# Six weight products moved from the weights' stage into the normalising stage, and the weights' split interleaved with the product chain

**Profiler page.** One profiled execution on the slowest core, in us unless ns is written; L12 is line 12 of the kernel. 1 busy time (PEld: TensorE's weight loads), 2 busy tenths in 40 slices (PEclk: granted clock), 3 DMA queues, 4 the chain that ended last, 5 costly groups with the idle time before them and its releaser, 6 DMA issues. The chain is left out here.

```text
span 3697.5 us, 81282 instructions
## 1 busy us (share of the span) xinstructions
PE 2845.6 (77%) x14287; PEld 1809.9 (49%) x14288; DVE 2487.3 (67%) x6521; ACT 1794.1 (49%) x4092; POOL 2031.4 (55%) x1999
## 2 busy tenths in 40 slices
PE   3558987888867888867888867777769998279984
PEld 3312224444444444444444445556547777179884
DVE  5379997899857899857899943333427774954442
ACT  1105864555554555554555555555553332156662
POOL 1020005677765677775677767666663330458884
PEclk9769998999968999968999968888959996589997
DMA  6100005677765677775677768888874552334445
GB/s 212 41 9 0 0 15 155 177 201 201 199 192 145 175 201 200 200 193 144 177 201 201 199 176 255 270 276 274 276 225 153 168 170 96 103 58 74 74 73 110
DMA packets 219151, 579.20 MB, mean 157 GB/s; under 512 B 36485, under 2 KB 80211, under 8 KB 218448
## 3 DMA queue, kind: packets, MB, share of 16 engines
q0 software_dynamic: 148192, 446.07, 45.6%
q1 hardware_dynamic: 56496, 90.64, 7.5%
q10 hardware_dynamic: 14400, 41.79, 3.0%
HBM read 512.21 MB, written 72.51 MB: 158 GB/s over the span
## 5 line engine op out<-in xcount | busy, mean ns | idle before, releaser
L964 POOL DMA_INDIRECT rows<-split_rows,other x1568 | 1528.3, 975 | 1021.9 <-issue 406.8
L972 ACT ACTIVATE apart<-ramp,minus 128x128 f32<-128x128 f32 x1952 | 677.2, 394 | 943.7 <-PE gps L1002 916.7
L1000 PE MATMUL gps<-rows,hot 128*128 x1952 | 677.2, 362 | 431.3 <-SPq L948 159.2
L712 PE MATMUL e_pp<-e_to_tile,e_to_slot 125*128 125x488 f16 x3200 | 842.9, 376 | 24.7 <-DVE e_to_tile L637 11.3
L987 DVE TENSOR_TENSOR acc<-acc,gps 128x258 f32 x976 | 411.1, 421 | 588.5 <-PE gps L1002 563.5
L1000 PEld LDWEIGHTS gps<-rows,hot 128*128 128x128 f32 x1952 | 410.0, 210 | 791.5 <-issue 786.3
L630 DVE SCALAR_TENSOR_TENSOR e_to_slot<-ramp,e_colsum,e_parts 125x256 f16<-125x256 f16 x1600 | 749.2, 475 | 2.9 <-DVE e_before L620 2.2
L1002 PE MATMUL gps<-rows,hot 128*128 x1952 | 580.0, 311 | 0.0
L637 DVE TENSOR_SCALAR e_to_tile<-ramp,e_before 125x488 f16<-125x488 f16 x1467 | 518.8, 354 | 0.0
L976 ACT ACTIVATE hot<-apart,g_one 128x256 fp32r<-128x256 f32 x976 | 496.3, 509 | 31.6
L712 PEld LDWEIGHTS e_pp<-e_to_tile,e_to_slot 125*128 125x128 f16 x3200 | 214.9, 98 | 418.7 <-DVE e_to_tile L637 278.8
(11 more groups left out here) (347 smaller groups left out, 4591.3 us busy)
## 6 DMA issues: line engine op xcount, KB each, us to landing
rows<-split_rows,other POOLq DMA_INDIRECT x1568
pre_rows<-bpre ACTq DMA_DIRECT2D x49, 512.0 KB, 4.6
upre<-pre_rows SPq DMA_DIRECT2D x49, 512.0 KB, 3.7
split_rows<-both SPq DMA_DIRECT2D x49, 257.0 KB, 3.2
bparts<-split_rows ACTq DMA_DIRECT2D x49, 257.0 KB, 6.5
uparts<-split_rows SPq DMA_DIRECT2D x49, 257.0 KB, 3.7
raw<-in_w_dram SPq DMA_DIRECT2D x16, 512.0 KB, 4.4
x_rows<-acc SPq DMA_DIRECT2D x49, 128.0 KB, 1.7
```

Source lines behind the costliest of these rows:

```text
L712: last = self.nc.tensor.matmul(R.pp[q][:, 0:R.tiles], R.to_slot[0:m, k, j, q, :], R.to_tile[0:m, k, j, :], start=False, stop=False)
L964: nc.gpsimd.indirect_dma_start(out=self.rows[:, at:at + SPLIT].bitcast(F32), out_offset=None, in_=A.split_dram[:, :], in_offset=bass.Indir ...
L972: last = nc.scalar.activation(self.apart[:, q % 2, g, :], T.ramp32[:, :], ACT.Square, bias=self.minus[:, ch % 2, bass.ds(t, 1)])
L1000: nc.tensor.matmul(self.ps[:, q % 2, 0:ACOLS], w, self.rows[:, bass.ds(at + g * SPLIT, ACOLS)], start=g == 0, stop=False)
```

**Old kernel.**

| what | value |
|---|---|
| measured time, median of 3 | 3709.35 us |
| profiled execution, its own time | 3699.48 us |
| its span | 3697.5 us |
| mean granted TensorE clock | 0.887 |
| TensorE / VectorE busy in the span | 77% / 67% |
| multiplications of the Gram matrix, first to last | 52.64 to 107.06 us |
| six multiplications of one block, from the start of the first to the start of the next block's, back to back late in the loop | 0.71 us |
| first instruction of the weights' stage | 110.55 us |
| first instruction of the stage after it | 183.21 us |
| copies of the recurrent weights, L407 and L408 | 0.67 and 0.43 us |
| split of one bias row, L413 and L415 | 0.81 and 1.48 us |
| one low piece of `WF`, L420 (mean of 5) | 1.206 us |
| one high piece, L368 (mean of 5) | 1.042 us |

**Computes.**

```python
xn = _layernorm(x)
# _srgnn_conv, in both directions of the edges:
xl = x @ W.T + b
agg = segment_sum(xl[src], dst) / max(cnt, 1)
inputs = concatenate([input_in, input_out])       # W_in, b_in / W_out, b_out
gi = inputs @ W_ih.T + b_ih                       # [N, 3 * 256]
gh = hidden @ W_hh.T + b_hh
r = sigmoid(i_r + h_r); z = sigmoid(i_i + h_i); n = tanh(i_n + r * h_n)
gnn = (1 - z) * hidden + z * n
# linear attention: q, k, v = heads(x @ W.T + b)
out = (q @ (k.T @ v / 6250)) @ Wfc.T + bfc
x = x + gnn + out
x = x + ffn(_layernorm(x))                        # 8 experts, top 2
```

**Modification.**

- The six products are made by TensorE inside the Gram loop, behind the blocks 9, 15, 21, 27, 33 and 39, into two sets of three PSUM banks. ScalarE evicts them, behind its work for the blocks 13, 19, 25, 31, 37 and 43. Both loops are written out for all 49 blocks; they had run four blocks a turn. `WF` is allocated ahead of the normalising stage.
- In the weights' stage the copies of the recurrent weights and the splits of two bias rows stand behind the second eviction, and the low pieces behind the third and the fourth. ScalarE starts the high pieces once the recurrent weights are copied; only the last piece waits for the chain. SyncE stores each row as it is split.
- The clearing of the two bias rows covers their last 512 elements each instead of 1280.

```diff
@@ -177,6 +177,9 @@
         both = sb("both", [P, SLOTS, SPLIT], F32R)
         xhi, xlo = both[:, :, 0:ACOLS], both[:, :, ACOLS:]
         pg = ctx.enter_context(nc.psum_tensor("pg", [P, 2, 512], F32))
+        pw = ctx.enter_context(nc.psum_tensor("pw_in", [P, 2, 3, 512], F32))
+        prod_ok, prod_used = s("prod_ok"), s("prod_used")
+        AT = {9 + 6 * m: m for m in range(6)}
         block = ctx.enter_context(nc.Block())
         NG = 7
         x_in = [s(f"x_in{g}") for g in range(NBLK // NG)]
@@ -213,9 +216,16 @@
                 if behind(b, SLOTS):
                     act.wait_ge(both_out[k], (b - k) * (16 // SLOTS))
                 nc.scalar.copy(xhi[:, k, 0:D], XN[:, bass.ds(b, 1), :].rearrange("p o f -> p (o f)")).then_inc(hi_ok, 1)
-            for b in range(SLOTS):
-                high(b, b)
-            cycle(NBLK, SLOTS, act, high, first=SLOTS)
+
+            def evict(m):
+                d, j = divmod(m, 3)
+                act.wait_ge(prod_ok, m + 1)
+                nc.scalar.copy(part(V.WF, j // 2, 2 * d, 2)[:, :, (j % 2) * D:(j % 2 + 1) * D], pw[:, m % 2, 0:2, 0:D])
+                nc.scalar.copy(V.row[0:1, 1 + d, j * D:(j + 1) * D], pw[0:1, m % 2, 2, 0:D]).then_inc(prod_used, 1)
+            for b in range(NBLK):
+                high(b, b % SLOTS)
+                if b - SLOTS in AT:
+                    evict(AT[b - SLOTS])
 
         @block.gpsimd
         def _(pool):
@@ -269,7 +279,24 @@
                     nc.tensor.matmul(pg[:, f, 0:ACOLS], lo, xhi[:, k, :], start=False, stop=False)
                     last = nc.tensor.matmul(pg[:, f, 0:D], hi, xlo[:, k, :], start=False, stop=False)
                 last.then_inc(gram_used, 1)
-            cycle(NBLK, SLOTS, pe, gram)
+
+            cut = ((0, P), (P, 2 * P), (2 * P, 2 * P + 1))
+
+            def product(m):
+                d, j = divmod(m, 3)
+                if m == 0:
+                    pe.wait_ge(V.w_in, 16 * V.loads)
+                if m >= 2:
+                    pe.wait_ge(prod_used, m - 1)
+                for a, out in enumerate((pw[:, m % 2, 0, 0:D], pw[:, m % 2, 1, 0:D], pw[0:1, m % 2, 2, 0:D])):
+                    for c in range(2):
+                        last = nc.tensor.matmul(out, V.win[:, d, c, cut[a][0]:cut[a][1]],
+                                                V.wih[:, 2 * d + c, j * D:(j + 1) * D], start=c == 0, stop=c == 1)
+                last.then_inc(prod_ok, 1)
+            for b in range(NBLK):
+                gram(b, b % SLOTS)
+                if b in AT:
+                    product(AT[b])
             for f in range(2):
                 last = nc.tensor.matmul(pg[:, f, 0:ACOLS], T.zeros16[:, 0:P], T.zeros16[:, 0:ACOLS], start=False, stop=True)
             last.then_inc(mm, 1)
@@ -298,6 +325,7 @@
         self.row = sb("row", [1, 3, GCOLS])
         self.bfc = sb("bfc", [1, D])
         self.bhh = sb("bhh", [1, 3 * D])
+        self.WF = sb("WF", [P, WCOLS])
         self.w_in, self.loads = s("w_in"), 0
 
     def load(self, eng, A):
@@ -345,25 +373,27 @@
         M1 = sb("M1", [P, 2, D + 1])
         rhi = sb("rhi", [1, 3, GCOLS], F32R)
         rlo = sb("rlo", [1, 3, GCOLS], F32R)
-        WF = sb("WF", [P, WCOLS])
+        WF = V.WF
         pw = ctx.enter_context(nc.psum_tensor("pw", [P, 4, 512], F32))
         NPIECE = 5
         PIECE = WCOLS // NPIECE
         block = ctx.enter_context(nc.Block())
-        mm, ev, rows_ok, aux_in, split_hi = (
-            s(n) for n in ("mm", "ev", "rows_ok", "aux_in", "split_hi"))
+        mm, ev, rows_ok, aux_in, split_hi, whh_ok = (
+            s(n) for n in ("mm", "ev", "rows_ok", "aux_in", "split_hi", "whh_ok"))
         @block.sync
         def _(sp):
-            sp.wait_ge(rows_ok, 6)
-            for d in range(3):
+            for i, d in enumerate((1, 2, 0)):
+                sp.wait_ge(rows_ok, 2 * i + 2)
                 sp.dma_start(W.aux[2 * d:2 * d + 1, :].bitcast(F32), rhi[0:1, d, :].bitcast(F32)).then_inc(aux_in, 16)
                 sp.dma_start(W.aux[2 * d + 1:2 * d + 2, :].bitcast(F32), rlo[0:1, d, :].bitcast(F32)).then_inc(aux_in, 16)
             sp.wait_ge(aux_in, 96)
 
         @block.scalar
         def _(act):
-            act.wait_ge(ev, 13)
+            act.wait_ge(whh_ok, 1)
             for q in range(NPIECE):
+                if q == NPIECE - 1:
+                    act.wait_ge(ev, 6)
                 cols = slice(q * PIECE, (q + 1) * PIECE)
                 nc.scalar.activation(W.hi[:, cols], WF[:, cols], ACT.Copy).then_inc(split_hi, 1)
 
@@ -371,7 +401,7 @@
         def _(dve):
             c = T.dve_chain
             dve.wait_ge(w_in, 16 * V.loads)
-            c.after(dve, nc.vector.memset(row[0:1, 1:3, :], 0.0))
+            c.after(dve, nc.vector.memset(row[0:1, 1:3, 3 * D:], 0.0))
 
             c.after(dve, nc.vector.memset(G[0:1, 2, D:D + 1], float(NODES)))
             c.after(dve, nc.vector.memset(KV[:, :, :], 0.0))
@@ -383,41 +413,42 @@
                     last = ins()
                 last.then_inc(ev, 1)
                 ev_n[0] += 1
+
+            def split_row(i, d):
+                nc.vector.tensor_copy(rhi[0:1, d, :], row[0:1, d, :]).then_inc(rows_ok, 1)
+                dve.wait_ge(rows_ok, 2 * i + 1)
+                nc.vector.tensor_tensor(rlo[0:1, d, :], row[0:1, d, :], rhi[0:1, d, :].bitcast(F32),
+                                        ALU.subtract).then_inc(rows_ok, 1)
+
+            def lows(q0, q1):
+                for q in range(q0, q1):
+                    dve.wait_ge(split_hi, q + 1)
+                    cols = slice(q * PIECE, (q + 1) * PIECE)
+                    nc.vector.tensor_tensor(W.lo[:, cols], WF[:, cols], W.hi[:, cols].bitcast(F32), ALU.subtract)
             nc.vector.memset(mark[:, :], 0.0).then_inc(ev, 1)
             evict(1, lambda: nc.vector.tensor_copy(G[0:1, 2, 0:D], pw[0:1, 0, 0:D]))
             evict(2, lambda: nc.vector.tensor_copy(T1[:, 0:2, :], pw[:, 0:2, 0:D]),
                   lambda: nc.vector.tensor_copy(T1[0:1, 2, :], pw[0:1, 2, 0:D]))
+            nc.vector.tensor_copy(part(WF, 2, 4, 2)[:, :, 0:D], whh[:, :, 2 * D:3 * D])
+            nc.vector.tensor_copy(part(WF, 0, 4, 2), whh[:, :, 0:2 * D]).then_inc(whh_ok, 1)
+            split_row(0, 1)
+            split_row(1, 2)
 
             heads = [(h // 4, (h % 4) * DK, h * DK) for h in range(HEADS)]
             evict(3, *[lambda a=a, p=p, q=q: nc.vector.tensor_scalar(
                 KV[p:p + DK, a, q:q + DK], pw[p:p + DK, a, q:q + DK], 1.0 / NODES, None, ALU.mult)
                 for a, p, q in heads])
+            lows(0, 2)
             evict(4, lambda: nc.vector.tensor_copy(M1[:, :, :], pw[:, 0:2, 0:D + 1]))
+            lows(2, NPIECE - 1)
 
             evict(5, lambda: nc.vector.tensor_copy(part(WF, 2, 4, 2)[:, :, D:2 * D], pw[:, 0:2, 0:D]),
                   lambda: nc.vector.tensor_tensor(row[0:1, 0, 4 * D:5 * D], pw[0:1, 2, 0:D], bfc[0:1, :], ALU.add))
 
-            n = 6
-            for d in range(2):
-                for j in range(3):
-                    evict(n, lambda: nc.vector.tensor_copy(part(WF, j // 2, 2 * d, 2)[:, :, (j % 2) * D:(j % 2 + 1) * D], pw[:, 0:2, 0:D]),
-                          lambda: nc.vector.tensor_copy(row[0:1, 1 + d, j * D:(j + 1) * D], pw[0:1, 2, 0:D]))
-                    n += 1
-
-            c.after(dve, nc.vector.tensor_copy(part(WF, 0, 4, 2), whh[:, :, 0:2 * D]))
-            c.after(dve, nc.vector.tensor_copy(part(WF, 2, 4, 2)[:, :, 0:D], whh[:, :, 2 * D:3 * D]))
             c.after(dve, nc.vector.tensor_tensor(row[0:1, 0, 0:2 * D], row[0:1, 0, 0:2 * D], bhh[0:1, 0:2 * D], ALU.add))
             c.after(dve, nc.vector.tensor_copy(row[0:1, 0, 3 * D:4 * D], bhh[0:1, 2 * D:3 * D]))
-            nc.vector.memset(mark[:, :], 0.0).then_inc(ev, 1)
-            for d in range(3):
-                nc.vector.tensor_copy(rhi[0:1, d, :], row[0:1, d, :]).then_inc(rows_ok, 1)
-                dve.wait_ge(rows_ok, 2 * d + 1)
-                nc.vector.tensor_tensor(rlo[0:1, d, :], row[0:1, d, :], rhi[0:1, d, :].bitcast(F32),
-                                        ALU.subtract).then_inc(rows_ok, 1)
-            for q in range(NPIECE):
-                dve.wait_ge(split_hi, q + 1)
-                cols = slice(q * PIECE, (q + 1) * PIECE)
-                nc.vector.tensor_tensor(W.lo[:, cols], WF[:, cols], W.hi[:, cols].bitcast(F32), ALU.subtract)
+            split_row(2, 0)
+            lows(NPIECE - 1, NPIECE)
 
         @block.tensor
         def _(pe):
@@ -446,13 +477,6 @@
                     [[KV[:, c, a:b] for a, b in cut[:2]] for c in range(2)], [wq[:, c, :] for c in range(2)])
             pe.wait_ge(ev, 5)
             product(three, [[M1[:, c, a:b] for a, b in cut] for c in range(2)], [wfc[:, c, :] for c in range(2)])
-            n = 6
-            for d in range(2):
-                for j in range(3):
-                    pe.wait_ge(ev, n)
-                    product(three, [[win[:, d, c, a:b] for a, b in cut] for c in range(2)],
```

(2 more changed lines are left out.)

**After the run.** New time over old: 0.9911, so faster.

The changed kernel takes 3675.02 us (median of 4 runs, 3665.64 to 3676.18), the kernel before 3708.04 us (4 runs, 3693.25 to 3711.0). The ratio is 0.9911, with a 95% interval of 0.9891 to 0.9931: 33.0 us less, between 25.6 and 40.4. The profiled execution of the changed kernel has a span of 3673.3 us.

A forecast was written before the change was run, and what follows sets the result against it. The prediction took the weights' stage to be bound by its serial TensorE-VectorE chain and tail, and the normalising loop by its stores: 3709.35 - 34 + 6, about 3681 us, between 3670 and 3692.

The forecast's parts named there:

- The chain and its tail bound the weights' stage: Weights' stage: removing six products, recurrent copies, two row splits, four low halves and part of the clear saves net 33.5 to 34 us.
- What moves ahead hides in the chain's waits: Weights' stage: copies and two splits, 5.7 us, hide under a 6.38 us product; two low halves, 2.4 us, under each of two.
- The last row's stores become the stage's end: End of weights' stage: the last row's pair of stores lands near 150.5 against 183.2, taking 1 to 2 us off the 35.
- The products cost the Gram loop about 1 us each, 6 us in all: Normalising stage's store-bound loop: each product makes ScalarE wait before evicting and refills the next slot late, 6 us back.
- The loops written out cost nothing: Gram loop: no cost for straight code in the sum; only the slower case had it stalling engines some 15 us.
- The strongest slower case: Each product stalls the store loop 4 us, straight code 15 more, later stages worsen: 3720 us; chance 0.02 for slower by over 0.2%.

**Why the prediction was right, and which term was off.**

The forecast was 3681 us, faster, within 3670 to 3692; measured were 3675.02. The main cause is that six weight products and most of a split left a serial tail that everything behind it waited for. In the weights' stage TensorE and VectorE took turns, one product every 4.05 us, six times, and 14.9 us of copies, row splits and low pieces followed. The changed kernel ends that stage at 149.48 us of its span instead of 183.21, 33.7 us earlier, and the measured medians differ by 33.0. Moving the products into the Gram loop, without the rest, moved the stage's end by 23.3 us, and the kernel took 20.0 us less by the medians, 23.3 by the ratio; interleaving the tail, with the products left in place, moved the end by 11.2 us, and the kernel took 11.1 and 12.6 us less. The ends' 34.5 us together are near the 33.7 of both: the halves add.

The forecast as a difference was 28 us (34 off the weights' stage, 6 back for the loop). The timed result, 33.0 us less and between 25.6 and 40.4, does not tell it from 33; the stage's end does, 33.7 against 28. That 33.0 and 33.7 agree so closely is in part luck: against 10 other runs of the kernel before, with a median of 3701.61 us, the changed kernel is 26.6 us faster, and the two profiled spans differ by 24.2. Of the 5.7 us that the stage's end came earlier than forecast, 2.3 are the products' cost in the loop, 2.1 the clock's in the chain, 0.8 a shorter gap between the loop and the weights' stage, and the rest is rounding. The gap was 2.6 to 3.6 us over six traces, and no run shows what sets it.

- **The chain and its tail bound the weights' stage.** Right. The stage went from 72.7 to 36.1 us, 36.6 less, where the forecast had 33.5 to 34. The six products with their evictions were 24.3 us of it, the shorter clear 1.3, and the tail 8.9 (14.9 to 6.0). The other 2.1 are none of the change's, and luck: the chain's last product ran at the full clock in this trace and mostly at half before (2.95 against 4.83 us), and the one ahead of it took 3.57 us against 3.79.
- **What moves ahead hides in the chain's waits.** Right. The copies and two row splits fill 126.95 to 132.46 us, and the next eviction, at 133.49, still waits 1.03 us for TensorE. Four low pieces stand ahead of the next two evictions, and these wait 1.27 and 0.78 us.
- **The last row's stores become the stage's end.** Right. The second of them is issued at 147.33 and the next stage starts at 149.48, 2.2 us later, while VectorE's last piece ends at 147.9.
- **The products cost the Gram loop about 1 us each, 6 us in all.** This term was too large. The loop grew by 3.7 us, and with the products left out of the changed kernel it took 54.3 us against 58.2, so they cost 3.9 us, 0.65 each (3 to 4.5 us in all, as the same loop varies by 0.8 us between traces). The mechanism behind the term was wrong as well: I had ScalarE wait for each product before it evicts, and refill the next slot late. It waited once, 0.7 us, in six evictions; in a kernel with the same loop and the old tail it waited three times, 1.8 us in all. The forecast also put 42.7 us of ScalarE's waits down to the stores; 18.1 of them are the one wait for the loop to begin, so 24.6 us in the loop were the stores'. What the products use is TensorE's own time. Each holds it 2.77 us (63.27 to 66.04); six are 16.6 us. The loop before was paced by its stores and left TensorE 12.0 us of recorded waits, which fell to 2.4 us, and smaller gaps that the profile does not record as waits; from 63.3 to 108.4 us it now works without a pause. With each product made twice the loop grew by another 14.9 us, 2.5 for each, though the evictions stayed six, and the waits fell to 0.5 us. The slack was nearly used up by the first set.
- **The loops written out cost nothing.** I had left them out of the sum (they stood only in the case for a slower end); with them written out and no products, the loop took 54.3 us against 54.4. For the whole kernel the answer is open: in the stage behind the weights', the last multiplication into `e_pp` starts 1972.9 and 1973.1 us after the end of the weights' stage in the two kernels with loops of four blocks a turn, and 1975.9 to 1977.2 us in the four with written-out loops. These 3 to 4 us are not in the forecast, and no run shows that the loops cause them.
- **The strongest slower case**, each product stalling the store loop by 4 us and straight code by 15 more, did not come: the cost per product was 0.65 us, straight code cost the loop nothing that can be seen, and the next stage 3 to 4 us if those are its doing. The 15 us rested on no row.

The Trainium skill, "FP8 and Floating Point Precision", section "TensorE Precision Notes", says that a true FP32 multiplication goes through the array in four passes. The trace agrees with that: an fp32 multiplication of the product takes 0.46 us of TensorE (2.77 over 6), an fp32r one of the Gram loop 0.12 us (0.71 over 6), 3.9 times as much at nearly the same width. So six products of 36 multiplications weigh as much here as 23 blocks of the loop.

**What to carry to other kernels.**

Look for work that needs nothing of the serial chain that it stands in; here six of ten products did not need the Gram matrix. Put it behind a loop that another resource paces, and compare its time on the engine that makes it with the waits that the trace shows for that engine: up to the slack it costs little (16.6 us of products for 3.9, with 12.0 us of recorded waits), beyond it nearly the full price (14.9 us for the next set). Then fill the waits that remain in the chain with the pieces of the tail, each as soon as its own inputs are there, and check who ends the stage afterwards: here it became a pair of small stores.

**What the runs showed of the hardware that was not expected.**

TensorE's granted clock stayed at half for 24 to 31 us, most of it busy work. It fell from 2.4 to 1.2 GHz about 3 to 4 us after the Gram loop, in the gap before the chain, in every trace (near 111.3 us in the kernel before, 114.4 in the changed one, by the profile's granted clock), and came back at different places of the same chain (near 142.0 and 138.3 us). Busy time by engine and granted clock (the number before the DMA share), first the kernel before, then the changed one, then the one with the products in the loop alone:

```profile
120.00:130.00 10.00, 8.90 (x19) 3.76 (x18) 1.01 (x2) 0.00 (x0) 0.00 (x0) 0.50 0.00 0
130.00:140.00 10.00, 7.54 (x16) 4.53 (x16) 2.19 (x9) 0.00 (x0) 0.00 (x0) 0.50 0.01 2
140.00:144.00 4.00, 2.96 (x9) 1.27 (x7) 1.00 (x2) 0.00 (x0) 0.00 (x0) 0.74 0.00 0
```

```profile
120.00:130.00 10.00, 8.90 (x19) 3.76 (x18) 3.95 (x6) 2.00 (x3) 0.00 (x0) 0.50 0.00 0
130.00:140.00 10.00, 7.54 (x17) 4.67 (x17) 7.54 (x15) 1.89 (x2) 0.00 (x0) 0.58 0.01 2
140.00:144.00 4.00, 2.44 (x11) 1.20 (x9) 3.22 (x5) 0.48 (x1) 0.00 (x0) 1.00 0.00 0
```

```profile
140.00:144.00 4.00, 3.96 (x10) 1.74 (x9) 0.01 (x1) 0.00 (x0) 0.00 (x0) 0.56 0.00 0
```

From 120 to 130 us TensorE was busy 8.9 of 10 us in all three, at half clock throughout. The chain's last product, the same six multiplications, took 4.83 us before, 2.95 in the changed kernel, in the one with interleaving alone and in the one without products, 5.26 with the products in the loop alone, and 5.17 with doubled products. The length goes with neither the loop nor the tail, so it is counted as chance, about 2 us either way; no run shows its cause. The Trainium skill, "TensorE: Matmul & The Clock Gate", section "What's actually happening", says that the default state is throttled and that activity releases the throttle. The fall in the gap agrees with it. The release does not follow as simply: TensorE was busy 8.9 of 10 us above and stayed at half, and no run here shows what else decides it.
